# First attention: the logarithm of the sums two units ahead, lead-in rows head by head, and turn and router as one matmul

## The chip, the cores and the metric

The kernel runs on one core of one Trainium2 chip. The metric is the device time of one execution in microseconds; three executions of the kernel before took 1020.04, 1020.16 and 1020.59 us. One further execution was profiled, and all rows below come from it.

The core's engines are named as in the profile: PE is TensorE (matmuls, PEld its weight loads), DVE is VectorE, ACT is ScalarE, POOL is GpSimd, and SP issues DMAs. Each engine runs its own list of instructions in order and waits at semaphores.

## What is computed

Two transformer layers over 4096 tokens (16 sequences of 256 tokens, width 128), in fp32. Each layer normalises, scales and shifts by a per-sequence modulation, adds a gated attention, normalises and modulates again, and adds a gated feed-forward network with routed experts. The parts that matter here:

```python
# layer 0, attention: 16 heads of 8, causal
scores = einsum('bhqd,bhkd->bhqk', q, k) / sqrt(HD)
attn_w = softmax(where(causal, -inf, scores))
attn = einsum('bhqk,bhkd->bhqd', attn_w, v) @ out_w + out_b
...
# layer 0, feed-forward: 8 experts of 256 hidden, one per token, and a shared one
logits = x_ @ router.T
idx = argmax(logits, axis=-1)
y = expert[idx](x_) + shared(x_)
...
# layer 1, feed-forward: the same over 7 experts of 512 and a skip choice, weighted by the softmax
logits = einsum('bsd,de->bse', x, router_w)
```

## The kernel before

Tokens stand in columns: a tile X or N is 128 features by 4096 tokens, cut into 8 chunks of 512 columns (CH). PS is the PSUM tensor of 8 banks. A fp32 matmul is two TensorE instructions; a transpose is one.

**First attention** (the loops `for t in range(A_STEPS)` of every engine, in step by semaphores). A unit t is one eighth of a batch (a sequence): b is t // 8, u is t % 8. In each unit TensorE makes the row scores of two heads of unit t (`row_scores`, lines 437 and 444: queries in rows, two banks of a ring of three, banks 0 to 2), from which VectorE takes the row maxima (`maxima`, lines 1200 and 1202). Eleven units later (`A_LAG`), as v = t - 11, TensorE makes the same heads' key scores with the maxima subtracted (`minus_maxima`, line 457, and `key_scores`, lines 466 and 469), ScalarE takes their exponentials (`exps`, line 922, a pair per unit), GpSimd cuts the causal triangle (line 1602), and `weigh` (line 486) sums values and the softmax's denominators. In units 0 to 10 there are no key scores yet; this is the lead-in. There, each unit of TensorE ends with `idle(1, A_PSO, SEQ)`, and unit 0 with two wider ones: matmuls into an unused bank, whose result nobody reads (line 373).

In a unit of rows alone the order on TensorE is: head 0's first 256 keys, head 1's first 256 keys, head 0's other 128 keys, head 1's other 128 keys. `row_scores` of head number n waits until VectorE has finished head n - 3 (semaphore a_mx).

The order of ScalarE within a unit is `exps`, then what is due in that unit: in u 1 `copy_maxima`, in u 4 `keep_weighed` of the batch two before (line 929: weighted values and sums to SBUF), in u 5 `take_qk` of the next batch, in u 7 `add_bias`, and in u 0 `invert_sums` of the batch three before. The sums lie on other partitions than the values; behind `keep_weighed`, SP moves them with four DMAs of 32 KB (line 289, for 14 of 16 batches; semaphores a_moved). `invert_sums` (lines 936 and 938) waits for all four and replaces the sums by exp(-ln(sum)), their reciprocals. VectorE multiplies with them in u 2 (`normalise`), and `out_project` follows in u 7. In units 7 and 0 VectorE also splits a batch's maxima into parts (`split_maxima`, `last_part`); `maxima` stands ahead of and behind them in the same list.

**Routing** (`moe`, once per layer, after the layer normalisation that it contains). The normalisation runs chunk by chunk through TensorE (centre, line 340; mean square, line 349), ScalarE (square, logarithm, exponential) and VectorE (scaling, line 1172; modulation into N, line 1162). Between the chunks TensorE runs `route(k - 3)`: `logits` (line 608: four matmuls of 8 columns, the tile of N as weights, the router as moving operand, into bank 6) and `turn_rows` (line 618: four transposes of N into bank 3 or 7, so that a token is a row). The rows are copied to SBUF by VectorE for even chunks (line 1346) and by ScalarE for odd ones (line 998, `keep_rows`), 512 columns each; a bank is turned into again once its copy is done. The last two chunks' logits stand ahead of their turned rows. VectorE then picks the expert of each token (lines 1390 to 1398, with the copy of chunk 6 in between), TensorE counts tokens per expert (lines 657 and 659), VectorE works out the place of each row (to line 1434), and GpSimd sends the rows, sorted by expert, to DRAM with 32 indirect DMAs (line 1662). Meanwhile TensorE, ScalarE and VectorE run the shared expert (`shared_in`, `shared_out`: lines 637, 639 and 646). `shared_in(0)` stands ahead of line 657 on TensorE. After that, slots of 128 sorted rows go through their expert (lines 677 to 703) and back.

Of the kernel before, what the change touches and what calls it, by code (L numbers as in the profile page):

```python
# [36 lines left out]
ROW = D + 2  # L37
RING, OUTS = 12, 8
# [3 lines left out]
def adaln_kernel(nc, a):  # L42
    ctx = ExitStack()
    with ctx:
# [8 lines left out]
        H = sb("H", [P, TILES * ROW])  # L53
# [54 lines left out]
        rw0 = sb("rw0", [P, 8])  # L108
# [4 lines left out]
        rw1 = sb("rw1", [P, 8])  # L113
# [41 lines left out]
        rows = [H[:, :].rearrange("p (t c) -> p t c", c=ROW), region[:, 0:TILES * ROW].rearrange("p (t c) -> p t c", c=ROW)]  # L155
# [7 lines left out]
        def col(n):  # L163
# [21 lines left out]
            "xt", "logits", "s_gate", "onehot", "counts", "step", "pos",  # L185
# [18 lines left out]
        XT = (3, 7)  # L204
# [6 lines left out]
        def u_bank(q):  # L211
# [8 lines left out]
        INVERT_STEPS = {8 * (b + 3) if b < BATCH - 2 else 8 * (b + 2) + 5: b for b in range(BATCH)}  # L220
# [10 lines left out]
        LD_A, LD_M0 = (7 + HEADS0) * 16, 11 * 16  # L231
        LD_L1 = (4 + HEADS1) * 16
        MOE = [dict(l=0, E=E0, NH=HID0 // P, HID=HID0, up=up0, gate=gate0, down=down0, rw=rw0, cap=E0 - 1, ln=LN_MODB0),
               dict(l=1, E=E1, NH=HID1 // P, HID=HID1, up=up1, gate=gate1, down=down1, rw=rw1, cap=E1 - 1, ln=LN_MODB1)]
        LOADS_AT = [[(n - r + RING - 1) // RING for r in range(RING)] for n in SLOTS_AT]

# [7 lines left out]
        def _(sp):  # L244
# [35 lines left out]
            sp.dma_start(rw1[:, :], a["rw1"]).then_inc(ld_m1, 16)  # L280
# [51 lines left out]
        def _(pe):  # L332
# [159 lines left out]
            for t in range(A_STEPS):  # L492
# [18 lines left out]
                if t == 0:  # L511
                    idle(2, A_PSO)
# [86 lines left out]
            def moe(c):  # L599
# [4 lines left out]
                def logits(k):  # L604
# [5 lines left out]
                    if k == NCH - 1:  # L610
                        m.then_inc(q["logits"], 1)

                def turn_rows(k):

                    if k >= 2:
                        pe.wait_ge(q["xt_odd" if k % 2 else "xt_even"], l * NCH // 2 + k // 2)
# [5 lines left out]
                def route(k):  # L622
                    logits(k)
                    turn_rows(k)

                ln(c["ln"], X, c["ready_pe"], lambda k: route(k - 3) if k >= 3 else None, at=LN_AT3)
                route(NCH - 3)
                logits(NCH - 2)
                logits(NCH - 1)
                turn_rows(NCH - 2)  # L630
                turn_rows(NCH - 1)
# [21 lines left out]
                pe.wait_ge(q["xt_even"], (l + 1) * NCH // 2)  # L653
                pe.wait_ge(q["xt_odd"], (l + 1) * NCH // 2)
# [199 lines left out]
            pe.wait_ge(ld_m1, 64)  # L854
# [6 lines left out]
        def _(act):  # L861
# [69 lines left out]
            def invert_sums(b):  # L931
# [4 lines left out]
                nc.scalar.activation(rec[:, :], rec[:, :], ACT.Ln).then_inc(a_inv, 1)  # L936
                act.wait_ge(a_inv, 2 * b + 1)
# [7 lines left out]
            for t in range(A_STEPS):  # L945
# [5 lines left out]
                if t in INVERT_STEPS:  # L951
                    invert_sums(INVERT_STEPS[t])
# [41 lines left out]
            def moe(c):  # L994
                NH, HID, l, q = c["NH"], c["HID"], c["l"], RS[c["l"]]
                def keep_rows(k):
                    act.wait_ge(q["xt"], k + 1)
                    nc.scalar.activation(rows[l][:, 4 * k:4 * k + 4, 0:D], PS[:, XT[1], :].rearrange("p (n d) -> p n d", d=D),
                                         ACT.Copy).then_inc(q["xt_odd"], 1)

                ln(c["ln"], lambda k: keep_rows(k - 4) if k >= 4 and k % 2 else None, at=LN_AT3, late=True)
                keep_rows(NCH - 3)
                keep_rows(NCH - 1)
# [106 lines left out]
        def _(dve):  # L1110
# [230 lines left out]
            def moe(c):  # L1341
                E, NH, HID, l, q = c["E"], c["NH"], c["HID"], c["l"], RS[c["l"]]

                def keep_rows(k):
                    dve.wait_ge(q["xt"], k + 1)
                    nc.vector.tensor_copy(rows[l][:, 4 * k:4 * k + 4, 0:D],
                                          PS[:, XT[0], :].rearrange("p (n d) -> p n d", d=D)).then_inc(q["xt_even"], 1)
# [418 lines left out]
```

## Time and profile before

| | before |
|---|---|
| median of three executions (lowest to highest) | 1020.16 us (1020.04 to 1020.59) |
| profiled execution | 1019.73 us |
| its span, first to last instruction | 1018.0 us |
| mean granted TensorE clock, share of 2.4 GHz | 0.98 |
| busy: PE / DVE / ACT / POOL | 936.7 / 622.2 / 553.5 / 461.5 us |
| first attention, lead-in (units 0 to 10) | about 39.8 to 61.0 us |
| first attention, steady batches | 14.83 us per batch |
| routing of layer 0, layer 1 | about 483 to 504, 795 to 817 us |

Busy time is an average over stages that have different limits, so the table says only where things are; what limits a stage is read from the chain of waits and from the timeline there. A "granted clock" of 1.00 is 2.4 GHz for TensorE, 0.50 is 1.2 GHz. The idle time in brackets at the end of a timeline row names the instruction whose semaphore came last.

### The profile page before, as it was taken

To read this page: it belongs to the slowest core of one execution; us is meant where nothing else is said; L and a number is where in the kernel's file an instruction comes from. 1 tells how busy PE (TensorE), PEld (TensorE's weight loads), DVE (VectorE), ACT (ScalarE), POOL (GpSimd) and SP (SyncE) were. 2 spreads that over 40 slices of the span, in tenths; PEclk is the share of its full clock that TensorE was granted. 3 is DMA by queue.
4 is the path that set the end of the run, shared out by engine and by line. 5 is a ranking of instruction groups with operands and counts; after the bars stand their busy time and mean duration, and the time that the engine had idled before them with its cause. 6 is when DMAs were issued, how large, how long until landed. Compare 5 with 4: busy or idle time off the path is not lost.

```text
span 1018.0 us, 21539 instructions
## 1 busy us (share of the span) xinstructions
PE 936.7 (92%) x7391; PEld 601.7 (59%) x7391; DVE 622.2 (61%) x2056; ACT 553.5 (54%) x1075; POOL 461.5 (45%) x697
## 2 busy tenths in 40 slices
PE   8999999999989979999994988789997999999997
PEld 3566777777754233334632886456654644499995
DVE  4788888888815966863642443577783553344444
ACT  6536767667657555565411555557785522245551
POOL 1146776777642946620065454335553044323331
PEclk9999999999999999999997999999999999999999
DMA  6720000000020000040011224200000000121115
GB/s 211 244 67 13 12 9 13 13 7 13 13 77 17 0 1 0 0 165 0 1 45 54 71 77 143 69 2 1 2 2 1 1 27 29 33 61 47 53 30 176
DMA packets 38329, 45.82 MB, mean 45 GB/s; under 512 B 7840, under 2 KB 31648, under 8 KB 37360
## 3 DMA queue, kind: packets, MB, share of 16 engines
q1 hardware_dynamic: 33712, 35.13, 11.2%
q0 software_dynamic: 4512, 9.32, 2.8%
q8 instruction: 62, 1.02, 0.4%
q14 instruction: 43, 0.35, 0.1%
HBM read 31.19 MB, written 18.69 MB: 49 GB/s over the span
## 4 chain that ended last, share of the span: by engine, by line
PE 80%; DVE 6%; ACT 6%; issue 4%; POOL 2%; DMA 1%; DVEq 0%; SPq 0%; ACTq 0%; POOLq 0%
PE PS L703 6%; PE PS L444 5%; PE PS L486 5%; PE PS L686 5%; PE PS L693 5%; PE PS L340 4%; PE PS L637 4%; PE PS L639 4%; PE PS L646 4%; PE PS L457 4%; PE PS L349 3%; PE PS L546 2%; PE PS L437 2%; PE PS L813 2%; PE PS L794 2%
## 5 line engine op out<-in xcount | busy, mean ns | idle before, releaser
L922 ACT ACTIVATE pw<-PS 128x384 f32<-128x384 f32 x256 | 111.5, 488 | 71.3 <-PE PS L466 68.6
L1602 POOL TENSOR_SCALAR_AFFINE_SELECT pw<-pw 128x256 f32<-128x256 f32 x256 | 105.1, 434 | 74.8 <-ACT pw L922 72.9
L1200 DVE CUSTOM_DVE_ANT_0 PS<-PS,above 128x256 f32<-128x256 f32 x256 | 115.7, 452 | 31.4 <-PE PS L437 31.2
L1668 POOL DMA_INDIRECT token_rows<-xnb,slot_in x77 | 74.0, 961 | 116.5 <-ACT xnb L1028 110.2
L1654 POOL TENSOR_TENSOR XS<-XS,N 128x512 f32<-128x512 f32 x64 | 81.2, 1292 | 55.4 <-DVE N L1278 34.7
L444 PE MATMUL PS<-kf,qm 32*128 32x256 f32 x512 | 103.3, 426 | 0.5 <-POOL qm L1611 0.5
L1454 DVE TENSOR_TENSOR rsb<-sqb,PS 128x256 f32<-128x256 f32 (+1 forms) x77 | 42.6, 553 | 96.6 <-PE PS L693 37.5
L1202 DVE CUSTOM_DVE_ANT_0 PS<-PS,above 128x128 f32<-128x128 f32 x256 | 84.5, 330 | 0.0
L1624 POOL TENSOR_SCALAR_AFFINE_SELECT pw<-pw 128x256 f32<-128x256 f32 x128 | 56.1, 472 | 59.6 <-ACT pw L1073 59.6
L1611 POOL TENSOR_SCALAR qm<-qs,qmask 128x256 f32<-128x256 f32 x64 | 59.7, 934 | 44.3 <-ACT kf L903 44.3
L1011 ACT ACTIVATE sqb<-PS 128x512 f32<-128x512 f32 x48 | 28.7, 597 | 91.6 <-PE PS L637 83.6
L1362 DVE TENSOR_TENSOR rsb<-sqb,PS 128x512 f32<-128x512 f32 x48 | 32.9, 688 | 71.6 <-PE PS L639 60.4
L469 PE MATMUL PS<-qm,kf 32*128 32x256 f32 x512 | 76.3, 374 | 0.0
L1172 DVE TENSOR_TENSOR xnb<-PS,rsb 128x512 f32<-128x512 f32 x56 | 38.7, 691 | 57.9 <-ACT rsb L888 48.8
L1662 POOL DMA_INDIRECT sorted_rows<-H,pos x32 | 31.0, 968 | 82.0 <-DVE pos L1434 66.8
L1662 POOL DMA_INDIRECT sorted_rows<-region,pos x32 | 30.8, 962 | 80.0 <-DVE pos L1434 48.6
L686 PE MATMUL PS<-xnb,pw 128*128 128x128 f32 x460 | 65.1, 278 | 0.0
L693 PE MATMUL PS<-xnb,pw 128*128 128x128 f32 x460 | 64.8, 278 | 0.0
L970 ACT ACTIVATE PS<-PS,cols 128x512 f32<-128x512 f32 x64 | 42.2, 662 | 37.5 <-PE PS L546 22.3
L437 PE MATMUL PS<-kf,qm 32*128 32x128 f32 x512 | 62.4, 270 | 0.0
L437 PEld LDWEIGHTS PS<-kf,qm 32*128 32x128 f32 x512 | 60.8, 185 | 0.8
L546 PE MATMUL PS<-N,wxs 128*128 128x512 f32 x112 | 59.2, 615 | 2.0 <-DVE N L1287 0.4
(214 smaller groups left out, 2364.1 us busy)
## 6 DMA issues: line engine op xcount, KB each, us to landing
sorted_rows<-empty_rows_dram SPq DMA_DIRECT2D x2, 2535.0 KB, 14.4
slot_in<-sorted_rows SPq DMA_DIRECT2D x77, 65.0 KB
N<-token_rows SPq DMA_DIRECT2D x16, 256.0 KB, 5.0
X<-xT_dram SPq DMA_DIRECT2D x8, 256.0 KB, 5.8
token_rows<-empty_rows_dram SPq DMA_DIRECT2D x1, 2048.0 KB, 23.8
ATT<-gate_dram SPq DMA_DIRECT2D x1, 2048.0 KB
XS<-down_dram SPq DMA_DIRECT2D x1, 2048.0 KB
H<-up_dram SPq DMA_DIRECT2D x1, 2048.0 KB
```

Of the source, the lines that this page charges most:

```text
L437: nc.tensor.matmul(PS[:, bank, SEQ:SEQ + P], qm[r, b % 3, g, 0:P], kf[r, b % 3, 0:P], start=True, stop=True).then_inc(a_s, 1)
L444: nc.tensor.matmul(PS[:, bank, 0:SEQ], qm[r, b % 3, g, P:SEQ], kf[r, b % 3, :], start=True, stop=True)
L469: m = nc.tensor.matmul(PS[:, bank, 0:SEQ], kf[r, b % 3, 0:P], qm[r, b % 3, g, :], start=False, stop=True, skip_group_check=True)
L546: nc.tensor.matmul(PS[:, k, :], wxs[:, :], V[:, s], start=False, stop=True, skip_group_check=True).then_inc(i_p, 1)
L686: m = nc.tensor.matmul(PS[:, b, n * P:(n + 1) * P], wgate[:, b, n * P:(n + 1) * P], xnb[:, b, 0:P], start=True, stop=True)
L693: m = nc.tensor.matmul(PS[:, 2 + b, n * P:(n + 1) * P], wup[:, b, n * P:(n + 1) * P], xnb[:, b, 0:P], start=True, stop=True)
L922: nc.scalar.activation(pw[:, w % 2, j + n, :], PS[:, A_PST + (2 * v + n) % 3, 0:3 * P], ACT.Exp).then_inc(a_p, 1)
L1200: nc.vector.tensor_tensor_reduce(x[:, 0:SEQ], x[:, 0:SEQ], above[:, :], 1.0, -3e38, ALU.add, ALU.max, mx[:, t // 8 % 2, 1, j, g:g + 1])
L1202: nc.vector.tensor_tensor_reduce(x[:, SEQ:SEQ + P], x[:, SEQ:SEQ + P], above[:, P:SEQ], 1.0, -3e38, ALU.add, ALU.max, mx[:, t // 8 % 2, 0, ...
L1602: m = nc.gpsimd.affine_select(x[:, :, SEQ * k:SEQ * k + P], x[:, :, SEQ * k:SEQ * k + P], [[0, 2], [1, P]], ALU.is_ge, 0.0, base=0, channe ...
L1654: nc.gpsimd.tensor_tensor(XS[:, s], XS[:, s], V[:, s], ALU.add).then_inc(i_x, 1)
L1668: nc.gpsimd.indirect_dma_start(token_rows[l][:, :], bass.IndirectOffsetOnAxis(slot_in[:, r, D:D + 1].bitcast(mybir.dt.int32), 0), slot_out ...
```

## The change

Three edits, in four engines' lists.

1. Lead-in. In units without key scores TensorE now finishes head 0 (256 keys, then 128) before head 1. The fillers of the lead-in (one per unit, two more in unit 0) are removed.
2. Reciprocal of the sums. `invert_sums` is cut in two. The logarithm, with the wait for the four DMAs, moves from u 0 to u 6 of the unit before, two units earlier, for the 14 batches whose sums go by DMA; the exponential stays where it was. For the last two batches both stay.
3. Routing. Identity and router stand side by side in one tile `turnw` of 136 columns per layer, and one matmul per tile of tokens yields the turned row (128 columns) and the logits (8 columns). Three tiles fit into a bank (408 columns), so 32 tiles make eleven turns over three banks (3, 6, 7); VectorE copies the six even turns and ScalarE the five odd ones, all 136 columns. The copied rows have a pitch of 136 instead of 130, and the logits are read from them in SBUF once all copies are done. The copy that stood within VectorE's choice of the expert is gone from there, and so is the separate wait for the logits.

```diff
+TURNED = D + 8
...
-        XT = (3, 7)
+        XT = (3, 6, 7)
+        TURNS = [range(3 * h, min(3 * h + 3, TILES)) for h in range(-(-TILES // 3))]
+        TAKEN = [len(TURNS[n::2]) for n in range(2)]
...
-        INVERT_STEPS = {8 * (b + 3) if b < BATCH - 2 else 8 * (b + 2) + 5: b for b in range(BATCH)}
+        LOG_STEPS = {8 * (b + 2) + (6 if b < BATCH - 2 else 5): b for b in range(BATCH)}
+        EXP_STEPS = {8 * (b + 3) if b < BATCH - 2 else 8 * (b + 2) + 5: b for b in range(BATCH)}
...
+        def turned_by(k):
+
+            return [h for h, tiles in enumerate(TURNS) if tiles[-1] // 4 == k]
...
-            for dst, src in ((down0, a["down0"]), (rw0, a["rw0"]),
+            for dst, src in ((down0, a["down0"]), (turnw[:, 0, 0:D], a["ident"]), (turnw[:, 0, D:], a["rw0"]),
...
-                if rows_on:
-                    row_scores(t, 0, False)
+                if rows_on and not keys_on:
+                    for n in range(2):
+                        row_scores(t, n, False)
+                        row_scores(t, n, True)
                 if keys_on:
+                    if rows_on:
+                        row_scores(t, 0, False)
                     key_scores(v, False)
-                if rows_on:
-                    row_scores(t, 1, False)
-                    row_scores(t, 0, True)
-                    row_scores(t, 1, True)
-                if keys_on:
+                    if rows_on:
+                        row_scores(t, 1, False)
+                        row_scores(t, 0, True)
+                        row_scores(t, 1, True)
                     key_scores(v, True)
-                if v < 0:
-                    idle(1, A_PSO, SEQ)
-                if t == 0:
-                    idle(2, A_PSO)
...
+                def route(k):
 
                     pe.wait_ge(ln_out, LNO + 8 * c["ln"] + k + 1)
-                    for n in range(4):
-                        m = nc.tensor.matmul(PS[:, 6, (4 * k + n) * 8:(4 * k + n + 1) * 8],
-                                             N[:, k * CH + n * P:k * CH + (n + 1) * P], c["rw"][:, :], start=True, stop=True)
...
-                    for n in range(4):
-                        m = nc.tensor.transpose(PS[:, XT[k % 2], n * P:(n + 1) * P], N[:, k * CH + n * P:k * CH + (n + 1) * P],
-                                                ident[:, :])
-                    m.then_inc(q["xt"], 1)
...
+                    for h in turned_by(k):
+                        if h >= 3:
+                            pe.wait_ge(q["xt_even" if h % 2 else "xt_odd"], l * TAKEN[(h - 3) % 2] + (h - 3) // 2 + 1)
+                        for i, t in enumerate(TURNS[h]):
+                            m = nc.tensor.matmul(PS[:, XT[h % 3], i * TURNED:(i + 1) * TURNED], N[:, t * P:(t + 1) * P],
+                                                 turnw[:, l, :], start=True, stop=True)
+                        m.then_inc(q["xt"], 1)
...
-            def invert_sums(b):
+            def log_sums(b):
                 if b < SPREAD_BY_DMA:
                     act.wait_ge(a_moved[b % 2], 64 * (b // 2 + 1))
                 else:
                     act.wait_ge(a_sh, b - SPREAD_BY_DMA + 1)
                 nc.scalar.activation(rec[:, :], rec[:, :], ACT.Ln).then_inc(a_inv, 1)
+
+            def exp_sums(b):
                 act.wait_ge(a_inv, 2 * b + 1)
                 nc.scalar.activation(rec[:, :], rec[:, :], ACT.Exp, scale=-1.0).then_inc(a_inv, 1)
...
-                keep_rows(NCH - 4)
-                dve.wait_ge(q["logits"], 1)
-                lgt = PS[:, 6, 0:256].rearrange("p (n e) -> p n e", e=8)
+                for k in range(NCH - 4, NCH):
+                    keep_rows(k)
+                dve.wait_ge(q["xt_even"], (l + 1) * TAKEN[0])
+                dve.wait_ge(q["xt_odd"], (l + 1) * TAKEN[1])
+                lgt = rows[l][:, :, D:]
...
                 link(nc.vector.reduce_max(top, cand, AX_X))
-                keep_rows(NCH - 2)
```

## Rows read from the trace of the kernel before

**Rows 1.** The page, part 4: chain that ended last, by engine

```profile
PE 80%; DVE 6%; ACT 6%; issue 4%; POOL 2%; DMA 1%; DVEq 0%; SPq 0%; ACTq 0%; POOLq 0%
```

**Rows 2.** Chain of waits, lead-in of the first attention: start us, us, what

```profile
45.83 0.63 PE PS L373 x2
...
51.80 0.43 PE PS L380 x2
```

**Rows 3.** View by stretches: length, busy PE, PEld, DVE, ACT, POOL, clock, DMA, GB/s

```profile
42.53:61.85 19.32, 19.32 (x130) 13.81 (x129) 16.11 (x94) 1.33 (x3) 3.05 (x4) 1.00 0.66 200
```

**Rows 4.** Timeline of the lead-in: start us, us, engine, line, what, idle before

```profile
46.15 0.33 DVE L1202 CUSTOM_DVE_ANT_0 PS<-PS,above 128x128 f32<-128x128 f32 x1
...
46.39 0.90 PE L444 MATMUL PS<-kf,qm 32*128 32x256 f32 x4
...
46.78 0.33 DVE L1202 CUSTOM_DVE_ANT_0 PS<-PS,above 128x128 f32<-128x128 f32 x1
...
47.34 0.43 DVE L1200 CUSTOM_DVE_ANT_0 PS<-PS,above 128x256 f32<-128x256 f32 x1 [0.17 <-PE PS L437]
```

**Rows 5.** Timeline, steady units 6 to 1: ScalarE's L922 and TensorE's L457

```profile
156.43 0.87 ACT L922 ACTIVATE pw<-PS 128x384 f32<-128x384 f32 x2
...
158.14 0.87 ACT L922 ACTIVATE pw<-PS 128x384 f32<-128x384 f32 x2 [0.83 <-PE PS L466]
...
159.10 0.34 PE L457 MATMUL PS<-mrow,selb 32*128 32x384 bf16 x2
...
160.16 0.87 ACT L922 ACTIVATE pw<-PS 128x384 f32<-128x384 f32 x2 [0.52 <-PE PS L466]
...
160.81 0.33 PE L457 MATMUL PS<-mrow,selb 32*128 32x384 bf16 x2
...
162.29 0.87 ACT L922 ACTIVATE pw<-PS 128x384 f32<-128x384 f32 x2
```

**Rows 6.** Chain of waits, unit 1 of the same batch

```profile
162.27 0.02 issue
```

**Rows 7.** Chain of waits: routing of both layers, slots of layer 1

```profile
484.48 0.79 PE PS L608 x8
485.27 0.49 PE PS L618 x4
...
503.89 0.45 PE PS L657
...
795.87 0.79 PE PS L608 x8
...
816.78 0.43 PE PS L657
...
991.53 0.89 PE PS L703 x8
```

**Rows 8.** View of line 289: fourth DMA of a typical batch, to landing

```profile
L289 SPq DMA_DIRECT2D rsb<-sqb x1: 590/590/590, 156.0 to 156.0; - x1
...
DMA to landing us min/median/max: 2.0/2.0/2.0
```

**Rows 9.** The same view of the worst batch's fourth DMA

```profile
L289 SPq DMA_DIRECT2D rsb<-sqb x1: 589/589/589, 126.3 to 126.3; - x1
...
DMA to landing us min/median/max: 3.6/3.6/3.6
```

**Rows 10.** DMA view of 124.4 to 130 us: instruction fetches, MB, share

```profile
q8 instruction: 1, 0.02, 1.4%
```

**Rows 11.** Timeline of VectorE, end of layer 0's routing

```profile
495.20 0.69 DVE L1346 COPY H<-PS 128x512 f32<-128x512 f32 x1
...
499.60 0.43 DVE L1390 TENSOR_REDUCE small<-PS 128x32 f32<-128x256 f32 x1 [0.93 <-PE PS L608]
```

**Rows 12.** View by stretches, ends of both routings (columns as in rows 3)

```profile
499.60:503.00 3.40, 3.40 (x11) 2.37 (x10) 3.00 (x8) 1.69 (x2) 0.00 (x0) 0.50 0.00 0
810.20:817.00 6.80, 6.80 (x20) 4.27 (x20) 4.18 (x12) 2.78 (x4) 0.00 (x0) 0.50 0.00 0
```

More of the change, by code:

```diff
@@ L52, in adaln_kernel @@
         X = sb("X", [P, TOK])
-        H = sb("H", [P, TILES * ROW])
+        H = sb("H", [P, TILES * TURNED])
         N = sb("N", [P, TOK])
@@ L154, in adaln_kernel @@
         slot_out = xnb[:, 2:4, :].rearrange("p a (b d) -> p (a b) d", d=D)
-        rows = [H[:, :].rearrange("p (t c) -> p t c", c=ROW), region[:, 0:TILES * ROW].rearrange("p (t c) -> p t c", c=ROW)]
+        rows = [x[:, 0:TILES * TURNED].rearrange("p (t c) -> p t c", c=TURNED) for x in (H, region)]
         sorted_rows = [nc.dram_tensor(f"sorted_rows{l}", (SLOTS * P, ROW), FP32) for l in range(2)]
@@ L184, in adaln_kernel @@
         RS = [{n: sem(f"r{l}_{n}") for n in (
-            "xt", "logits", "s_gate", "onehot", "counts", "step", "pos",
+            "xt", "s_gate", "onehot", "counts", "step", "pos",
             "dispatched", "s_up", "s_silu", "s_hidden", "s_sum", "s_x",
@@ L652, in moe @@
                 shared_in(0)
-                pe.wait_ge(q["xt_even"], (l + 1) * NCH // 2)
-                pe.wait_ge(q["xt_odd"], (l + 1) * NCH // 2)
+                pe.wait_ge(q["xt_even"], (l + 1) * TAKEN[0])
+                pe.wait_ge(q["xt_odd"], (l + 1) * TAKEN[1])
                 pe.wait_ge(q["onehot"], 1)
@@ L950, in _ @@
                     copy_maxima(b - 1)
-                if t in INVERT_STEPS:
-                    invert_sums(INVERT_STEPS[t])
+                if t in LOG_STEPS:
+                    log_sums(LOG_STEPS[t])
+                if t in EXP_STEPS:
+                    exp_sums(EXP_STEPS[t])
                 if u == 4 and b >= 2:
@@ L996, in keep_rows @@
                 def keep_rows(k):
[L997 to L1003, printed above, removed]
+                    for h in turned_by(k):
+                        if h % 2:
+                            act.wait_ge(q["xt"], h + 1)
+                            t, n = TURNS[h][0], len(TURNS[h])
+                            nc.scalar.activation(rows[l][:, t:t + n, :],
+                                                 PS[:, XT[h % 3], 0:n * TURNED].rearrange("p (n d) -> p n d", d=TURNED),
+                                                 ACT.Copy).then_inc(q["xt_odd"], 1)
+                ln(c["ln"], lambda k: keep_rows(k - 4) if k >= 4 else None, at=LN_AT3, late=True)
+                for k in range(NCH - 4, NCH):
+                    keep_rows(k)
                 if l:
@@ L1344, in keep_rows @@
                 def keep_rows(k):
-                    dve.wait_ge(q["xt"], k + 1)
-                    nc.vector.tensor_copy(rows[l][:, 4 * k:4 * k + 4, 0:D],
-                                          PS[:, XT[0], :].rearrange("p (n d) -> p n d", d=D)).then_inc(q["xt_even"], 1)
-                ln(c["ln"], N, mod[:, l, 4, :], mod[:, l, 3, :],
-                   between=lambda k: keep_rows(k - 4) if k >= 4 and k % 2 == 0 else None, at=LN_AT3)
-                keep_rows(NCH - 4)
-                dve.wait_ge(q["logits"], 1)
-                lgt = PS[:, 6, 0:256].rearrange("p (n e) -> p n e", e=8)
+                    for h in turned_by(k):
+                        if h % 2 == 0:
+                            dve.wait_ge(q["xt"], h + 1)
+                            t, n = TURNS[h][0], len(TURNS[h])
+                            nc.vector.tensor_copy(rows[l][:, t:t + n, :],
+                                                  PS[:, XT[h % 3], 0:n * TURNED].rearrange("p (n d) -> p n d", d=TURNED)
+                                                  ).then_inc(q["xt_even"], 1)
+                ln(c["ln"], N, mod[:, l, 4, :], mod[:, l, 3, :],
+                   between=lambda k: keep_rows(k - 4) if k >= 4 else None, at=LN_AT3)
+                for k in range(NCH - 4, NCH):
+                    keep_rows(k)
+                dve.wait_ge(q["xt_even"], (l + 1) * TAKEN[0])
+                dve.wait_ge(q["xt_odd"], (l + 1) * TAKEN[1])
+                lgt = rows[l][:, :, D:]
                 todo, added = [0], [0]
@@ L1662, in moe @@
                     nc.gpsimd.indirect_dma_start(sorted_rows[l][:, :], bass.IndirectOffsetOnAxis(pos[:, n:n + 1], 0),
-                                                 rows[l][:, n, :], None).then_inc(q["dispatched"], 16)
+                                                 rows[l][:, n, 0:ROW], None).then_inc(q["dispatched"], 16)
                 def send(k):
```

32 lines of the change are left out of this document (9 added, 23 removed).

## Prediction

> **What bounds the kernel now.** I read the page first: TensorE carries 80% of the chain that ended last [rows 1], so an edit counts where it takes TensorE work, or a wait of TensorE, off that chain. The change touches three stages, and each has another limit, so I then read each stage by itself: the chain of waits (what ended last), the timeline (who starts when), and one row of a view by stretches for clock and busy time.
>
> Lead-in of the first attention (units 0 to 10, 42.5 to 61.9 us). The chain is TensorE throughout, and per unit 0.63 us of it are filler matmuls of line 373 [rows 2]. VectorE, which takes the row maxima, is busy 16.11 of 19.32 us [rows 3]: it waits, since both heads of a unit come at its end. One head costs VectorE 0.63 us (46.15 to 46.78), and a head's scores take TensorE 0.95 us from their first instruction to VectorE's start (46.39 to 47.34) [rows 4]. Without fillers VectorE is the limit here.
>
> Steady units. Eight units of a batch take 14.83 us. At units 0 and 1 two things come late. ScalarE's pair of line 922 starts 1.06 us after line 457 at unit 0 (159.10 to 160.16), but 1.48 us after it at unit 1 (160.81 to 162.29) [rows 5]. In unit 0 ScalarE holds the logarithm and the exponential, so they look guilty. The chain says no: ScalarE adds 0.02 us after TensorE has released the pair [rows 6]. The 0.42 us in excess comes from VectorE, which in units 7 and 0 also splits the maxima and so frees a bank of scores late.
>
> Routing of the two feed-forward stages (about 483 to 504 and 795 to 817). The chain is TensorE: a chunk of four tiles costs 0.79 us for the logits and 0.49 us for the turned rows [rows 7].
>
> **Part 1, lead-in.** Removed: a filler per unit and two more in unit 0. If VectorE merely loses its idle time, the gain is 19.32 - 16.11 = 3.2 us [rows 3]. Two corrections oppose each other. The projection of the next batch in unit 5 (0.43 us [rows 2], and as much for its second half) still stands ahead of a head that has only 0.14 us to spare (three banks: 3 x 0.63 us, less 0.95 for the scores and 0.8 for a head's own pass): a stall of 0.8 remains. On the other side instructions of VectorE overlap when they run without a wait: 22 heads x 0.63 = 13.9, with 1.3 for values and splits 15.2, against 16.1 busy. I take **-3.2**; bounds -2.4 (stall, no overlap gained) and -4.0 (overlap, no stall). The heads' new order puts no more work on TensorE: one head's four instructions still fit into 0.65 us, about VectorE's pitch.
>
> **Part 2, logarithm two units ahead.** The exponential stays; unit 0 of ScalarE loses 0.67 us, which by [rows 6] is worth 0.02 us per batch: nothing. What is added is a wait. The sums are moved by four DMAs, issued from unit 4, the fourth 1.8 us after the first; in a typical batch it is issued at 156.0 and takes 2.0 us to land: 157.97 [rows 8]. In the old place, unit 0, it had landed long before. In the new place ScalarE arrives when its pair of unit 6 ends, at 157.30 (156.43 + 0.87), and the next pair, of unit 7, should start at 158.14 [rows 5]. So ScalarE waits 0.67 us, then the logarithm holds it 0.57 (0.63 less overlap, with 0.05 to wake): the pair of unit 7 starts at 158.54, 0.40 late. Queued behind it is the pair that frees the bank for line 457 of unit 0: that takes 0.65 us from the pair's start, 159.19 for 159.10. TensorE is 0.1 us late, which the late VectorE at unit 1 (0.42) swallows: **0** for a typical batch, and there are six of these.
>
> In the other eight of 14 batches the fourth DMA lands later; in seven of them an instruction fetch of 16 KB (0.02 MB in the view) runs at that moment on the same DMA engines, as in the worst [rows 10]. The worst lands 3.6 us after its issue at 126.3, at 129.95 [rows 9], where ScalarE arrives at 127.65. Waits of ScalarE in the eight, in the same way: 0.95, 0.95, 1.36, 1.40, 1.50, 1.63, 2.01 and 2.31 us. Of each, 0.27 us is idle time of ScalarE anyway and 0.31 us is slack of TensorE (159.10 less 158.79), so line 457 is late by the wait less 0.58: 7.5 us together. With 0.42 of each swallowed at unit 1, **+4.1** remains. Bounds: 0 (no fetch collides), +8.1 (nothing is swallowed, the typical batches' 0.1 included). I take 4.1, as VectorE's lateness is in the trace.
>
> The Trainium skill (DMA: Bandwidth & Descriptors, Rules for kernel authors) tells one to issue a DMA early and to wait for its semaphore late; by it this edit is a step back, and [rows 8, 9] show by how much.
>
> **Part 3, turn and router in one matmul.** Removed per tile: two logit instructions and one transpose, 1.28 / 4 = 0.32 us [rows 7]. Added: a matmul of 136 columns in two instructions. Eight instructions of 128 columns take 0.89 us at the full clock [rows 7], so 0.118 each, 0.24 per tile, 0.71 for a turn of three tiles. VectorE copies six turns, ScalarE five, 408 columns each: 0.58 us on VectorE, scaled from 0.69 us for 512 [rows 11]. Laid out along the first layer: the routes of chunks 0 to 2 hold 4 turns, 2.84 us instead of 3.84, so the variance of chunk 6 comes 1.0 us earlier. Then turn 5 waits for the copy of turn 2, which stands on VectorE behind that chunk's normalisation: it starts at 494.8, and TensorE idles about 1.6 us. Turns 5 to 10 then follow with small waits until 499.2, the last copy ends at 499.8, and the first reduction starts there instead of 499.60 [rows 11]. So VectorE's chain starts later than before. It is 0.6 us shorter (the copy inside it is gone), and TensorE reaches the counting matmul (line 657) when it ends, at 502.1, with the shared projection done by 500.9. Before: 503.89 [rows 7], since TensorE was still routing and then ran at 1.2 GHz (granted clock 0.50 from 499.6 to 503.0, right after its 8-column matmuls [rows 12]). Gain 1.8. The second layer keeps the same times 311.4 us later (795.87 for 484.48 [rows 7]): 813.5 for 816.78 [rows 7], 3.3 us; there the clock was 0.50 for 6.8 us [rows 12]. Both carry to the end: behind line 657 come VectorE's positions, GpSimd's row transfers and a shared network bound by TensorE. I take **-5.0**. Bounds: -3.9 if the half clock comes at the same places, -6 if the copies never hold a turn. The extra DMAs of the weights (an identity per layer) stand on SP's queue before 40 us, ahead of nothing that waits: 0. The wider pitch of the rows (136) leaves the row transfers' bytes alone: 0.
>
> **Sum.** -3.2 + 4.1 - 5.0 = -4.1. The profiled execution took 1019.73 us (span 1018.0 and 1.7 around it): 1015.6. The median of the runs is 0.43 above it, so I predict **1016.1 us** (1020.16 - 4.1).
>
> **Rivals.**
> A, the logarithm is free: the four DMAs land in time or the slack swallows all. Then -8.2: 1012.0. For it: six batches already cost nothing. Against: eight land after ScalarE's free time.
> B, the logarithm decides, and it gets slower: nothing is swallowed at unit 1 and the fetches hit nearly every batch at the 0.9 us that the late ones lose on average (7.5 / 8). 14 x 0.9 = 12.6, less 8.2: +4.4, 1024.6. It turns the sign once a batch loses 0.59 us on average; this trace has 0.29 to 0.58.
> C, the clock: fillers gone, TensorE falls to 1.2 GHz in the lead-in, where a head then takes twice 0.65 us and TensorE paces; over 6.8 us, the longer of the two stretches at 0.50 [rows 12], that costs 3.4 us, and if the routing keeps its half clock too, 1.1 more: 1020.6. Against: granted clock 1.00 there [rows 3], and four 32-row matmuls per head remain.
> The Trainium skill (TensorE: Matmul & The Clock Gate, Part 1) states that the clock is low by default and that activity lifts it; by that rule alone C would be the forecast. The steady units, with hardly a filler and the clock up, speak against it.
> D, the change does not do what it says: three banks give no room, the copies hold the turns, and routing gains only what the clock gives back (2 us). 1019.1.
>
> **How the numbers follow.** Forecast (own range 1014 to 1018) 0.50, A 0.18, B 0.10, C 0.12, D 0.10. A measurement tells about 0.2% (2 us) from no change, so faster means under 1018.1 and slower over 1022.2. Faster: the forecast, A, and a little of D: 0.70. Same: C, most of D, the forecast's edge: 0.19. Slower: B and a bad C: 0.11. The range reaches from A's side, 1011.5, to the bad end of C, 1021.5; B is left out.
>
> **What would show it.** Lead-in: VectorE's waits for line 437 in units 0 to 10 nearly gone but for one behind the projection; first line 457 near 57.8 instead of 61.0. Logarithm: ScalarE idle 0.7 us or more before it, released by DMA, in every batch but the last two, and batches longer than 14.83 us where a fetch falls into the four microseconds behind unit 4. Routing: line 657 at 1.8 and 3.3 us less after the stage's start, no stretch at half clock. I am wrong if ScalarE waits for the DMAs and TensorE's period stays 14.83 in all batches, or if the routing's copies, not TensorE, set its end by more than worked out here.

## The result and the profile after

The changed kernel takes 1028.72 us (median of ten executions, 1026.31 to 1032.19); the kernel before took 1020.10 us beside it (ten, 1016.31 to 1025.65). The ratio is 1.0083, with a 95% interval of 1.0059 to 1.0106: slower, where 1016.1 us was predicted. The profiled execution has a span of 1025.6 us against 1018.0.

TensorE's share of the chain that ended last fell from the 80% of [rows 1]; DMA gained two points, and ScalarE, VectorE, SP's queue and "issue" (time in which an engine waited for nothing that the profile shows) one each (the page of the changed kernel, part 4):

```profile
PE 74%; ACT 7%; DVE 7%; issue 5%; DMA 3%; POOL 2%; SPq 1%; DVEq 0%; ACTq 0%; POOLq 0%
```

**Lead-in.** The view by stretches of the changed kernel, columns as in [rows 3], first the same stretch as there, then a finer cut:

```profile
42.53:61.85 19.32, 16.69 (x74) 13.13 (x75) 13.39 (x78) 0.84 (x2) 2.97 (x4) 0.60 0.67 199
...
43.00:56.70 13.70, 12.58 (x56) 9.81 (x56) 7.98 (x47) 0.84 (x2) 0.43 (x1) 0.50 0.94 277
56.70:60.10 3.40, 2.58 (x18) 2.22 (x16) 3.19 (x20) 0.00 (x0) 2.30 (x3) 1.00 0.05 14
60.10:73.70 13.60, 12.78 (x80) 9.92 (x78) 8.80 (x51) 3.10 (x7) 2.89 (x7) 0.50 0.01 2
```

[Rows 3] had 130 matmuls at a granted clock of 1.00. Here TensorE runs at 0.50, 1.2 GHz, for 27.3 of the 30.7 us from 43.0 on, in stretches of 13.7 and 13.6 us with 3.4 us at full clock between them. VectorE, which was to be the limit, has less to do per microsecond than before (13.39 for 16.11 us). The timeline of the changed kernel shows what stood there when the clock fell, and the rows that answer to [rows 4] (lines 1203 and 1201 are VectorE's maxima, 452 and 445 the scores):

```profile
43.32 1.39 PE L452 MATMUL PS<-kf,qm 32*128 32x256 f32 x3 [2.06 <-DVE mx L1203]
...
45.76 1.42 PE L452 MATMUL PS<-kf,qm 32*128 32x256 f32 x3
45.95 0.33 DVE L1203 CUSTOM_DVE_ANT_0 PS<-PS,above 128x128 f32<-128x128 f32 x1
...
46.58 0.33 DVE L1203 CUSTOM_DVE_ANT_0 PS<-PS,above 128x128 f32<-128x128 f32 x1
...
47.44 0.43 DVE L1201 CUSTOM_DVE_ANT_0 PS<-PS,above 128x256 f32<-128x256 f32 x1 [0.47 <-PE PS L445]
```

TensorE had idled 2.06 us, waiting for VectorE. In the kernel before, fillers stood in that place, by its timeline:

```profile
40.65 2.42 PE L373 MATMUL PS<-wmod,center 128*128 128x256 f32 x6
```

VectorE's pitch of 0.63 us is as predicted (45.95 to 46.58), but its idle time ahead of the next pair grew from 0.17 to 0.47 us, since the scores now run at 1.2 GHz. The first matmul of line 457 (now 465) comes 41.24 us after the stage's normalisation starts, instead of 37.83, and the batch behind it takes 18.91 us instead of 14.84: 7.5 us lost.

**Logarithm.** Timeline of the changed kernel: TensorE's line 465 at the start of three batches, and ScalarE's logarithm (line 929) with the pair behind it, in a typical batch and in a late one:

```profile
142.90 0.34 PE L465 MATMUL PS<-mrow,selb 32*128 32x384 bf16 x2
...
151.06 0.63 ACT L929 ACTIVATE rsb<-rsb 128x512 f32<-128x512 f32 x1 [0.67 <-DMA rsb<-sqb]
151.59 0.85 ACT L915 ACTIVATE pw<-PS 128x384 f32<-128x384 f32 x2
153.27 0.87 ACT L915 ACTIVATE pw<-PS 128x384 f32<-128x384 f32 x2 [0.46 <-PE PS L474]
155.27 0.87 ACT L915 ACTIVATE pw<-PS 128x384 f32<-128x384 f32 x2 [0.61 <-PE PS L474]
157.62 0.34 PE L465 MATMUL PS<-mrow,selb 32*128 32x384 bf16 x2
...
167.07 0.63 ACT L929 ACTIVATE rsb<-rsb 128x512 f32<-128x512 f32 x1 [1.96 <-DMA rsb<-sqb]
167.60 0.85 ACT L915 ACTIVATE pw<-PS 128x384 f32<-128x384 f32 x2
...
173.33 0.34 PE L465 MATMUL PS<-mrow,selb 32*128 32x384 bf16 x2
```

The typical wait is the 0.67 us that was predicted, and the batch takes 14.72 us (142.90 to 157.62). The late one waits 1.96 us and takes 15.71 us. The chain of waits of the late batch now goes through SP and the fourth DMA, while none of the DMAs of [rows 8] and [rows 9] stood on the chain before. A row of the chain, and from the list of waits the whole (us in total, times, longest us):

```profile
163.78 3.27 DMA rsb<-sqb
```

```profile
ACT rsb L929 <- DMA rsb<-sqb: 15.3, 14, 2.0
```

An instruction fetch of 16 KB lies in that moment too, as in [rows 10]. The 13 batches behind the first take 195.26 us (83.25 to 278.51) instead of 192.59 (75.85 to 268.44): 2.7 us lost.

**Routing.** Chain of waits of the changed kernel, layer 0 (line 618 the merged matmuls, 1350 VectorE's copies, 1397 the first reduction, 650 the counting matmul), and the ends of both routings by stretches; they answer to [rows 7, 11, 12]:

```profile
500.40 1.39 PE PS L618 x12
...
505.31 0.50 DVE H L1350
...
505.95 1.63 PE PS L618 x12
507.59 2.83 PE PS L618 x22
510.45 0.45 DVE H L1350
...
510.92 0.43 DVE small L1397
...
513.32 0.61 PE PS L650
```

```profile
509.70:513.40 3.70, 2.51 (x12) 1.23 (x11) 2.82 (x9) 2.39 (x3) 0.00 (x0) 1.00 0.00 0
820.40:827.20 6.80, 5.61 (x20) 2.59 (x19) 5.81 (x15) 3.40 (x5) 0.00 (x0) 1.00 0.01 2
```

A turn takes 0.69 us (twelve instructions in 1.39), no half clock is left at either end, and a copy (505.31) stands on the chain ahead of the last turns. From the stage's first matmul the counting one comes after 28.02 us (before 29.52) in layer 0 and 29.01 us (before 31.65) in layer 1: 1.5 and 2.6 us gained.

**The account.** +3.3 to the end of the lead-in (64.34 for 61.01 us from the span's start), +4.1 in the batch behind it, +2.7 in the other batches, -1.5 and -2.6 in the routing make +6.0; the span grew by 7.7. The rest, +1.7, lies in stages that the change leaves alone, mainly around half-clock stretches that come elsewhere. Two of the changed kernel, by stretches:

```profile
387.80:398.00 10.20, 8.55 (x10) 3.03 (x10) 2.66 (x4) 3.90 (x7) 5.02 (x4) 0.50 0.00 1
650.60:654.00 3.40, 3.40 (x9) 1.83 (x8) 0.92 (x3) 0.60 (x1) 0.00 (x0) 0.50 0.20 53
```

and in the kernel before, in the stage of the first row:

```profile
376.70:383.50 6.80, 5.16 (x6) 1.67 (x6) 3.51 (x6) 3.68 (x5) 3.17 (x3) 0.50 0.01 2
```

What moves them is not shown. Outside the lead-in, its first batch and the routing the clock stands at 0.50 for 30.7 us in both profiles, and single executions of one kernel differ by more than this rest (1016.31 to 1025.65 us before).

### The profile page after: what moved, and what is told of

It reads as the page before. It is cut to its first block, busy times and chain, and to the rows that moved or that the text cites. A ratio compares the mean times of both kernels' runs of the same rounds, so it can differ in the third digit from the quotient of the medians.

```text
span 1025.6 us, 21375 instructions
## 1 busy us (share of the span) xinstructions
PE 928.9 (91%) x7301; PEld 595.4 (58%) x7301; DVE 622.0 (61%) x2060; ACT 550.6 (54%) x1077; POOL 460.9 (45%) x697
## 4 chain that ended last, share of the span: by engine, by line
PE 74%; ACT 7%; DVE 7%; issue 5%; DMA 3%; POOL 2%; SPq 1%; DVEq 0%; ACTq 0%; POOLq 0%
PE PS L696 6%; PE PS L679 5%; PE PS L686 4%; PE PS L348 4%; PE PS L452 4%; PE PS L639 4%; PE PS L632 4%; PE PS L494 4%; PE PS L630 4%; PE PS L357 3%; PE PS L465 3%; PE PS L553 2%; PE PS L806 2%; PE PS L787 2%; DMA rsb<-sqb 2%
## 5 line engine op out<-in xcount | busy, mean ns | idle before, releaser
L452 PE MATMUL PS<-kf,qm 32*128 32x256 f32 x512 | 106.9, 449 | 4.4 <-DVE mx L1203 3.9
L445 PEld LDWEIGHTS PS<-kf,qm 32*128 32x128 f32 x512 | 64.1, 197 | 1.9
```

Of the source, the lines that this page charges most:

```text
L445: nc.tensor.matmul(PS[:, bank, SEQ:SEQ + P], qm[r, b % 3, g, 0:P], kf[r, b % 3, 0:P], start=True, stop=True).then_inc(a_s, 1)
L452: nc.tensor.matmul(PS[:, bank, 0:SEQ], qm[r, b % 3, g, P:SEQ], kf[r, b % 3, :], start=True, stop=True)
```

## The experiments

Theory 1: the fillers held TensorE at 2.4 GHz through the lead-in; without them it falls, and that is the loss. Theory 2: the logarithm waits for the DMAs and delays the pair behind it. Theory 3: the routing gains what was worked out, and one copy bounds it. The rivals: that the new head order brings the clock down, that the place of the logarithm costs by itself, that the parts disturb one another. Each kernel's ratio is to the kernel before on the same chip. The median of the kernel before is 1019.88 us for the first four kernels of the table, 1017.58 for the next three and for the logarithm one unit ahead, and 1019.34 for the table's last and the other three kernels below. "Lead-in" is the time from the stage's first matmul of the normalisation to the first of line 457. The two times in us are read from the one profile of each kernel.

| kernel | ratio (95% interval) | lead-in, us | batch behind it, us |
|---|---|---|---|
| before | | 37.83 | 14.84 |
| lead-in edit alone | 1.0072 (1.0046 to 1.0098) | 41.82 | 19.01 |
| logarithm alone | 1.0045 (1.0024 to 1.0065) | 37.81 | 14.84 |
| routing alone | 0.9966 (0.9950 to 0.9982) | 37.82 | 14.83 |
| all three, with fillers | 1.0027 (1.0013 to 1.0041) | 37.76 | 14.82 |
| fillers gone, old order | 1.0108 (1.0092 to 1.0125) | 43.14 | 19.76 |
| new order, with fillers | 1.0005 (0.9992 to 1.0017) | 37.78 | 14.83 |
| half fillers, new order, routing | 1.0063 (1.0046 to 1.0081) | 44.84 | 18.37 |
| fillers to unit 7, new order, routing | 1.0014 (0.9994 to 1.0034) | 36.79 | 19.04 |

### One part at a time

**The lead-in edit alone**: the kernel before with the new branch of the rows and without the fillers.

```diff
+                if rows_on and not keys_on:
+                    for n in range(2):
+                        row_scores(t, n, False)
+                        row_scores(t, n, True)
...
-                if v < 0:
-                    idle(1, A_PSO, SEQ)
-                if t == 0:
-                    idle(2, A_PSO)
```

> The kernel before with the lead-in edit alone (heads one by one, fillers gone). Both theories expect the lead-in's loss of the changed kernel here: the first line 457 at about 64.3 us instead of 61.0 and the next batch 4 us longer, 7 us slower in all (1027). Theory 1 (clock): most of 43 to 74 us at a granted clock of 0.50. Theory 2 (order): the loss comes from one head's four instructions following each other in the same rows of the array, and is there at whatever clock. If the loss needs the other edits, the time is near 1017, as the prediction's first part had it.

Measured 1028.76 us, +7.3 us by the ratio. By stretches, granted clock 0.50 from 44.6 to 75.4 us:

```profile
44.60:75.40 30.80, 28.60 (x149) 22.40 (x147) 19.60 (x112) 3.94 (x9) 5.78 (x10) 0.50 0.33 97
```

The loss is in this edit.

**The logarithm alone**: `log_sums` and `exp_sums` with their two tables of steps, nothing else.

```diff
-        INVERT_STEPS = {8 * (b + 3) if b < BATCH - 2 else 8 * (b + 2) + 5: b for b in range(BATCH)}
+        LOG_STEPS = {8 * (b + 2) + (6 if b < BATCH - 2 else 5): b for b in range(BATCH)}
+        EXP_STEPS = {8 * (b + 3) if b < BATCH - 2 else 8 * (b + 2) + 5: b for b in range(BATCH)}
```

> The kernel before with the logarithm alone moved two units ahead. Theory: ScalarE waits for the four DMAs in each of 14 batches; a batch takes 14.7 us where they land in time for the slack and 15.2 to 15.7 where a fetch comes between, 2.5 to 3 us slower in all (1023), clock and the rest as before. Rival: the slack hides the wait and the time stays within 0.5 us. Second rival, from the prediction's upper bound: plus 8 us.

Measured 1025.76 us, +4.6 us. The list of waits:

```profile
ACT rsb L937 <- DMA rsb<-sqb: 16.8, 14, 2.5
```

Typical batches take 14.69 us, the six late ones 15.36 to 16.22, a little beyond the 15.7 expected; together with the rest +3.7 us in the profile. Theory 2 holds.

**The routing alone**: the changed kernel with the old lead-in and the logarithm back in unit 0.

```diff
-        LOG_STEPS = {8 * (b + 2) + (6 if b < BATCH - 2 else 5): b for b in range(BATCH)}
+        LOG_STEPS = {8 * (b + 3) if b < BATCH - 2 else 8 * (b + 2) + 5: b for b in range(BATCH)}
```

> The kernel before with turn and router merged alone. Theory: layer 0 from its first centring to the counting matmul 1.5 us shorter (29.5 to 28.0), layer 1 2.6 us shorter (31.65 to 29.0), 4.1 us in all (1016); no half clock between 499 and 503 or 810 and 817. Rival: the copies set the pace, and only what the clock gave back (about 2 us) is gained.

Measured 1016.51 us, -3.5 us: faster than both kernels. The three single parts sum to +7.3 + 4.6 - 3.5 = +8.4, against +8.5 for all of them: the parts are not seen to disturb one another, though the intervals would hide some 4 us.

### Fillers or head order

**The changed kernel with its fillers back** (all other edits kept):

```diff
+                if v < 0:
+                    idle(1, A_PSO, SEQ)
+                if t == 0:
+                    idle(2, A_PSO)
```

> The changed kernel with the fillers of the lead-in put back, the heads still one by one. Theory 1 (clock): granted clock 1.00 from 42 to 74 us, first line 457 at about 61 us or earlier and the first batch 14.7 us again; about 8 us faster than the changed kernel (1020). Theory 2 (order): fillers only add TensorE work, so the lead-in is no shorter than in the changed kernel, and the time 1028 or more.

**The kernel before without fillers** (those four lines removed, old head order):

> The kernel before without the filler matmuls of units 0 to 10, the heads in their old order, nothing else. Theory (the clock): TensorE falls to 1.2 GHz in the lead-in as it does in the changed kernel, granted clock 0.50 for 20 us or more between 43 and 76 us, the first matmul with the maxima 3 to 5 us later than the 61.0 of the kernel before, the first batch after the lead-in near 19 us; 1026 to 1029 us. Rival (the fillers are idle weight, and the new head order brings the clock down): granted clock 1.00, lead-in 2 to 3 us shorter, 1017 to 1018 us.

**The kernel before with the new head order** (the branch of the first diff, fillers kept):

> The kernel before with the head-by-head order of the lead-in alone, all fillers kept. Theory (the clock): nothing, since the fillers still set the pace of TensorE: first matmul with the maxima at 60.5 to 61.5 us, clock 1.00, 1020 us within its noise. Rival (the order is itself harmful, by holding the first head's bank longer or by making TensorE wait for VectorE twice in a unit): a lead-in 1 us or more longer. Other rival (the order gives VectorE its first head early): 1 us or more shorter.

Measured 1022.20, 1029.22 and 1018.91 us. By stretches, first the changed kernel with fillers, then the kernel before without them, then the new order with them:

```profile
42.00:61.30 19.30, 19.30 (x131) 14.07 (x129) 15.99 (x94) 1.33 (x3) 2.99 (x4) 1.00 0.69 203
```

```profile
43.60:77.00 33.40, 30.30 (x157) 22.29 (x161) 19.97 (x114) 4.42 (x11) 5.92 (x10) 0.50 0.31 93
```

```profile
42.53:61.85 19.32, 19.32 (x130) 14.11 (x129) 15.94 (x94) 1.33 (x3) 2.89 (x4) 1.00 0.67 200
```

Wherever all fillers stand the clock is 1.00, with either order; wherever they are gone it is 0.50. Theory 1 holds and the head order is cleared: with fillers it changes nothing. At half clock it may even help: lead-in and first batch take 60.8 us with it and 62.9 without, in one profile each, and the intervals of the two kernels' ratios overlap. The 2.7 us that the changed kernel with fillers still loses lie within the intervals of the logarithm's loss less the routing's gain (+1.1).

### Fewer fillers

**Half fillers**: the new order, the merged routing, the logarithm in unit 0, and 128 columns instead of 256 for the filler of each unit.

```diff
-                    idle(1, A_PSO, SEQ)
+                    idle(1, A_PSO, P)
```

> The changed kernel with the logarithm back in unit 0 and with fillers, but the filler of each unit only 128 columns wide instead of 256 (about 0.32 us instead of 0.63); the two wide ones of unit 0 stay. Theory (fillers hold the clock, and VectorE limits a lead-in that TensorE does not): if half of them hold it, the lead-in is shorter by 1 to 3 us than with all of them and the kernel comes to 1014 to 1015.5 us, granted clock 1.00 throughout 43 to 76 us; if they do not hold it, the clock falls to 0.50 there and the kernel comes to 1023 us or more. With whole fillers and this routing 1016.5 us was measured.

**Fillers to unit 7**: whole fillers, but none in units 8 to 10.

```diff
-                if v < 0:
+                if t < 8:
                     idle(1, A_PSO, SEQ)
```

> The changed kernel with the logarithm back in unit 0 and with whole fillers in units 0 to 7, none in units 8 to 10 of the lead-in. Theory (the fillers of the whole lead-in hold the clock): granted clock at 0.50 from about 56 us on, first batch longer than 16 us, 1020 us or more. Rival (fillers are wanted only behind the long idle stretch ahead of the lead-in): clock 1.00, three fillers of 0.63 us less on the chain, first matmul with the maxima 0.5 to 1.9 us earlier, 1014.5 to 1016 us for a kernel before of 1020.

Measured 1025.56 and 1020.90 us; with this routing and all fillers it was 1016.51. By stretches, half fillers first:

```profile
42.53:47.40 4.87, 4.87 (x28) 3.44 (x27) 4.41 (x26) 0.00 (x0) 0.73 (x1) 0.96 1.12 344
47.40:76.00 28.60, 28.01 (x147) 21.98 (x146) 16.03 (x91) 3.53 (x9) 5.17 (x8) 0.50 0.27 76
```

```profile
42.53:57.80 15.27, 14.91 (x92) 10.71 (x90) 12.65 (x74) 0.84 (x2) 3.11 (x4) 1.00 0.85 251
57.80:69.70 11.90, 11.22 (x77) 9.33 (x77) 7.98 (x47) 3.10 (x7) 3.17 (x7) 0.57 0.01 2
```

Half fillers hold the clock to about 47 us only. There TensorE had not idled ahead of the fall: the first row has it busy for 4.87 of 4.87 us, and behind it, at 0.50, for 28.01 of 28.60 us. So idle time alone, such as the 2.06 us of the changed kernel, does not explain the fall; which property of the fillers holds the clock stays open. With fillers to unit 7 the clock falls at 59.5 us, behind the units that had them (the 0.57 of the second row is a mean over both levels). There the lead-in itself is 1.04 us shorter (36.79 for 37.83), so while the clock was up, leaving out three fillers of 0.63 us did gain; the batch behind it loses 4.2 us. What the whole lead-in would gain without fillers at 2.4 GHz was not measured, since no kernel here had both.

### Where the logarithm stands

**One unit ahead** (unit 7) and **three units ahead** (unit 5), each with the logarithm edit alone; the diff is to that kernel, and three units ahead has 5 in the place of 7:

```diff
-        LOG_STEPS = {8 * (b + 2) + (6 if b < BATCH - 2 else 5): b for b in range(BATCH)}
+        LOG_STEPS = {8 * (b + 2) + (7 if b < BATCH - 2 else 5): b for b in range(BATCH)}
```

> The kernel before with the logarithm one unit ahead of its exponential (unit 7) instead of two (unit 6). Theory (the wait for the four DMAs of the sums is the cost): ScalarE arrives 1.7 us later than with two units, so only the latest landings still hold it: 0 to 0.7 us in all, batches of 14.83 us nearly everywhere, 1020 us within its noise. Rival (any place other than unit 0 costs, since the logarithm stands ahead of a pair of exponentials that TensorE waits for): about as much as in unit 6, 2.5 to 3.7 us longer than before, all batches alike.

> The kernel before with the logarithm three units ahead of its exponential (unit 5) instead of two. Theory (ScalarE stands and waits for the last of the four DMAs, with its next pair of exponentials queued behind): ScalarE arrives 1.7 us earlier than with two units, the landing stays where it is, so it waits some 2.4 us in a typical batch, of which 0.31 us of slack and 0.42 us of a later stall are to be had back: 1.4 us for each of the six typical batches and 2.2 us for each of the eight late ones, 26 us together (20 to 32): about 1044 us. Rival (the logarithm's own 0.57 us ahead of a pair is the cost, wherever it stands): as in unit 6, 2.5 to 3.7 us.

Measured 1017.23 us (0.9996, 0.9982 to 1.0010) and 1080.57 us (1.0612, 1.0572 to 1.0652). The lists of waits, one unit ahead and three units ahead:

```profile
ACT rsb L937 <- DMA rsb<-sqb: 0.6, 2, 0.3
```

```profile
ACT rsb L937 <- DMA rsb<-sqb: 41.6, 14, 4.2
```

So the place costs nothing by itself; the wait does: 0.6 us of it are free, 16.8 cost 4.6, and 41.6 cost 62 us. The last was expected at 26, and the timeline of ScalarE and a view by stretches show what was left out:

```profile
156.36 0.87 ACT L923 ACTIVATE pw<-PS 128x384 f32<-128x384 f32 x2 [0.32 <-PE PS L467]
159.90 0.63 ACT L937 ACTIVATE rsb<-rsb 128x512 f32<-128x512 f32 x1 [2.67 <-DMA rsb<-sqb]
160.44 0.46 ACT L903 ACTIVATE qs<-PS,cols 128x256 f32<-128x256 f32 x1
160.79 0.46 ACT L904 ACTIVATE kf<-PS,cols 128x256 f32<-128x256 f32 x1
161.15 0.87 ACT L923 ACTIVATE pw<-PS 128x384 f32<-128x384 f32 x2
```

```profile
159.90:166.60 6.70, 4.91 (x36) 3.86 (x40) 2.11 (x11) 3.46 (x8) 3.46 (x6) 0.58 0.01 2
```

In unit 5 not only a pair is queued behind the wait, but the next batch's queries and keys (lines 903 and 904), and TensorE's clock, 1.00 throughout these batches before, falls in ten of the 14 (here to a mean of 0.58). Three batches with the typical wait keep 1.00 and take 17.5 us, 2.7 more than 14.83, where 1.4 was expected: the wait and what is queued behind it. The ten take 18.6 to 20.4 us, as later landings and the half clock come on top. The Trainium skill (TensorE: Matmul & The Clock Gate, Part 1) describes a kernel whose waits for DMAs bring the clock down again and again. This trace agrees in part: TensorE stands for 2.63 us behind ScalarE in the batch shown and its clock falls, but it stands as long in those three batches too, and there it does not.

### The copy that holds a turn

**Routing alone, with VectorE's copies one chunk earlier in its list**:

```diff
-                   between=lambda k: keep_rows(k - 4) if k >= 4 else None, at=LN_AT3)
-                for k in range(NCH - 4, NCH):
+                   between=lambda k: keep_rows(k - 3) if k >= 3 else None, at=LN_AT3)
+                for k in range(NCH - 3, NCH):
                     keep_rows(k)
```

> The merged routing alone, with VectorE's copies of turned rows one chunk earlier in its queue. Theory (turn 5 stands still for 1.75 us, since the copy of turn 2 that frees its bank stands on VectorE behind the normalisation of chunk 6): the copy starts about 1 to 1.7 us earlier, TensorE's idle time ahead of the last turns shrinks by as much, and the counting matmul comes 0.5 to 1.2 us earlier in each layer, 1 to 2.4 us in all. Rival (the normalisation chain, not the copy, sets when the last turns can run, or the earlier copy delays it): no change within 0.3 us, or later.

Timeline of layer 0, first with the copies where the change has them, then one chunk earlier (the normalisations start at 475.20 and 475.19):

```profile
495.12 0.57 DVE L1351 COPY H<-PS 128x408 f32<-128x408 f32 x1
...
495.84 4.46 PE L619 MATMUL PS<-turnw,N 128*128 128x136 f32 x34 [1.75 <-DVE H L1351]
...
503.20 0.61 PE L651 MATMUL PS<-qm,onesb 128*128 128x256 bf16 x1 [1.19 <-DVE qm L1405]
```

```profile
495.25 2.70 PE L619 MATMUL PS<-turnw,N 128*128 128x136 f32 x18 [0.47 <-DVE N L1164]
...
502.52 0.61 PE L651 MATMUL PS<-qm,onesb 128*128 128x256 bf16 x1 [1.19 <-DVE qm L1405]
```

TensorE's idle time falls from 1.75 to 0.47 us, and the counting matmul comes 0.7 us earlier in layer 0 and 0.25 in layer 1 (28.79 for 29.04 us after the start): the copy did hold the turn, and behind it VectorE's normalisation takes over. In layer 1 TensorE's idle time falls as much, but the gain is less than expected; what holds it there is open. The time is 1015.87 us (0.9961, 0.9940 to 0.9983); from the routing alone (0.9966) it can't be told apart.

### The parts that are worth keeping

**All three edits, with fillers, the logarithm one unit ahead**:

```diff
-        LOG_STEPS = {8 * (b + 2) + (6 if b < BATCH - 2 else 5): b for b in range(BATCH)}
+        LOG_STEPS = {8 * (b + 2) + (7 if b < BATCH - 2 else 5): b for b in range(BATCH)}
...
+                if v < 0:
+                    idle(1, A_PSO, SEQ)
+                if t == 0:
+                    idle(2, A_PSO)
```

> The changed kernel with its fillers back and the logarithm one unit ahead instead of two: head order and merged routing kept. Theory (fillers hold the clock, one unit ahead costs nothing, the merged routing is the gain): 1015.5 to 1017 us for a kernel before of 1020, clock 1.00 in the lead-in. Rival (the parts disturb one another, the half clock comes back at the routing's ends): 1019 us or more.

Measured 1014.91 us (0.9965, 0.9944 to 0.9986), faster than both kernels, and as fast as the routing alone: it is the routing that gains.

## Why the prediction was wrong

**Part 1 failed.** It took -3.2 us for the lead-in, from VectorE's idle time [rows 3], at an unchanged clock. VectorE's pitch of 0.63 us was right, but TensorE didn't stay at 2.4 GHz: measured +7.5 us, a miss of 10.7, nearly all of what separates 1016.1 from 1028.7. The fall was a rival, C, at a chance of 0.12, and it was underrated in two ways. The argument against it, "granted clock 1.00 there", read from a stretch in which the fillers ran; it could not say what the clock does without them. "The steady units, with hardly a filler and the clock up" compared with units that hold key scores and value sums as well as row scores. The kernel without fillers but otherwise unchanged settles both. And C's price kept the gain of 3.2 us and took the longer of the two half-clock stretches at the routing's ends, 6.8 us [rows 12], though the same trace holds one of 17.1 us (547.3 to 564.4). Here half clock took 27.3 us, until well into the first batch. So the range ended below the result. The rule of the Trainium skill (TensorE: Matmul & The Clock Gate, Part 1) that the prediction set aside, a clock that is low by default and that activity lifts, agrees with the fall when the fillers go. That TensorE's activity lifts it again these rows bear out only in part: with half fillers the clock stood at 0.50 over 28.60 us of which TensorE was busy for 28.01.

The new order of the heads cost nothing at full clock, as said, but it gained nothing either: with fillers the lead-in is 37.78 for 37.83 us. The stall that bounds the gain at -2.4 is 0.7 us and not 0.8 by its own terms (2 x 0.43 less 0.14), which changes nothing here.

**Part 2 held, a term was mis-sized.** Predicted +4.1; +2.7 in the changed kernel, +3.7 (profile) and +4.6 (time) alone. The wait of a typical batch, 0.67 us, was exact. The price of a late one was worked out as its wait less 0.58 and less 0.42: for the six late waits of the changed kernel (1.44, 1.43, 1.96, 1.88, 1.42, 1.70) 3.8 us, and their batches are together 3.4 us longer than 14.83. In the late batch shown line 457 is 1.31 us late for the wait of 1.96, and 0.43 of it is made up at unit 1, so both deductions were about right. Six late landings were found in both kernels where eight were expected; the two that are missing were priced at waits of 0.95, which the deductions bring to nothing. So the late batches were priced 0.7 us too high in all, and the typical batch was mis-sized too: priced at 0, it is some 0.11 us shorter, 0.8 us over the seven of them. The pair of unit 1 starts 2.00 us after that of unit 0 (153.27 to 155.27) where [rows 5] had 2.13. It is not the logarithm's absence from unit 0 that does this: one unit ahead it is absent too, and the typical batch still takes 14.83 us. So the 0.02 of [rows 6] stands, and the cause of the 0.11 is open. The rule of the Trainium skill (DMA: Bandwidth & Descriptors, Rules for kernel authors) to issue a DMA early and wait for it late, which the prediction named against this edit, agrees with all four places measured. Rival A (free) falls, rival B's price per batch is not reached.

**Part 3 held; its gain was a little smaller.** Predicted -1.8 and -3.3, measured -1.5 and -2.6 in the profile, and -3.5 in time for the routing alone (-5.1 to -1.8). Its working was close: first reduction 25.6 us after the stage's start, as predicted (499.8 less 474.2; 510.92 less 485.30 measured), turn 5 held by the copy of turn 2 for 1.75 us (1.6 predicted), counting matmul at 502.2 on the time scale of before (502.1 predicted) and 813.9 (813.5). Of the 0.9 us missing, 0.4 is the start of the counting matmul before: the prediction took the entries of the chain (503.89 and 816.78 [rows 7]), while the timeline has it begin at 503.72 and 816.57. The other 0.5 is mostly layer 1, whose turns come a little later after its start than a shift of layer 0 by 311.4 us gives. The half clock at both ends is gone, as said; by the profile's 4.1 rival D's 2 us is refuted, though the time's interval alone would still hold it.

## What to carry to other kernels

A filler matmul on the critical path may look like pure cost; before pricing its removal, ask what the clock does without it, and price that case over the whole stage and into the next one, not by a half-clock stretch of another stage. The clock row of a stretch says nothing about the stretch without the work that fills it. A wait that moves earlier on an in-order engine costs by what is queued behind it: walk that list unit by unit, since one more unit ahead turned 4.6 us into 62.

## What the runs showed that was not expected

- Half the filler columns were worse for the lead-in than none with the new order (44.84 for 41.82 us): the clock held only to about 47 us, and behind that the fillers that were left, too, ran at 1.2 GHz.
- The half clock outlasts the stage that lost its fillers: in the changed kernel, after 3.4 us at full clock, it came back and went on to 73.7 us, 9 us past the lead-in's end (64.3), in a batch that ran at 1.00 before. It cost more there (4.1 us) than in the lead-in (3.4).
- With the logarithm three units ahead TensorE stands for 2.6 us in eight batches with the typical wait, and its clock falls to 1.2 GHz in five of them but stays at 2.4 GHz in three. With half fillers it fell though TensorE was busy without a break. So the length of the last idle stretch does not tell whether the clock falls.
- Half-clock stretches in stages that no edit touches move between kernels (376.7 to 383.5 before, 387.8 to 398.0 after) and with them the stage around them takes 110.2 us where it took 108.6.
